# Performer attention in a graph transformer: query scores first, key scores in halves, contexts later and on both heads' columns

## The diff under test

A pair's query scores come first in each step. The key scores of the next pair are made in two halves, in the first two steps of the pair (four node tiles each), and the contexts of a pair stand in its third step, ahead of the transposes. Key scores alternate between two `expk` buffers. A context matmul streams the 130 columns of both heads, and VectorE copies the 65 columns of its own head. The exponentials of the keys, the key bias and the turning of the last norms are moved to match.

```diff
     for g in range(STEPS + 2):
         pair, s = divmod(g, NT // 2)
-        if s == 0 and g < STEPS:
-            yield "ctx", pair
-            if pair + 1 < NH // 2:
-                yield "ddk", pair + 1
         if g < STEPS:
             yield "ddq", g
+            if s < 2 and pair + 1 < NH // 2:
+                yield "ddk", g
+        if s == 2 and g < STEPS:
+            yield "ctx", pair
         if 1 <= g <= STEPS:
             yield "tr", g - 1
         if g >= 2:
             yield "at", g - 2
...
+def ddk_ahead(g):
+    pair, s = divmod(g, NT // 2)
+    return pair + 1, range(2 * s, 2 * s + 2)
...
-        expk = at("expk", [P, 2, NT, M], f32, "nat")
+        expk = [at(f"expk{n}", [P, 2, NT, M], f32, region) for n, region in enumerate(("nat", "ht"))]
...
                     if what == "ddk":
-                        ddk(g)
+                        ddk(*ddk_ahead(g))
+                        if g == 0:
+                            turn_norms(3)
                     elif what == "ddq":
+                        if s == 0:
+                            written_a(("q", pair, H - 1))
                         scores(qS, pair, s, [bank("a", ("ddq", g, j)) for j in range(2)], a_full)
...
-                                of_head = slice((DH + 1) * j, (DH + 1) * (j + 1))
                                 for m in range(MT):
-                                    context = ps[:, m * (DH + 1):(m + 1) * (DH + 1)]
+                                    context = ps[:, 2 * m * (DH + 1):2 * (m + 1) * (DH + 1)]
                                     for t in range(NT):
-                                        nc.tensor.matmul(context, expk[:, j, t, nodes(m)], V[:, t, g, of_head],
+                                        nc.tensor.matmul(context, expk[g % 2][:, j, t, nodes(m)], V[:, t, g, :],
                                                          start=t == 0, stop=False)
-                                    last = nc.tensor.matmul(context, eps_k[:].to_broadcast([P, P]), vsum[:, g, of_head],
+                                    last = nc.tensor.matmul(context, eps_k[:].to_broadcast([P, P]), vsum[:, g, :],
                                                             start=False, stop=True)
...
-                        if s and pair + 1 < NH // 2:
-                            part_ = 2 * (s - 1) + j
-                            exp_k(pair + 1, (2 * NT * part_ + 5) // 6, (2 * NT * (part_ + 1) + 5) // 6)
+                        part_ = 2 * ((s + 2) % 4) + j
+                        if part_ < 6 and NT // 2 <= g + 2 <= STEPS + 1 and g + 2 < 4 * (NH // 2):
+                            exp_k((g + 2) // 4, (2 * NT * part_ + 5) // 6, (2 * NT * (part_ + 1) + 5) // 6)
...
                             nc.vector.tensor_copy(ctx_sb[:, g % 2, j, :, :],
-                                                  ps[:, 0:MT * (DH + 1)].rearrange("p (m d) -> p m d", m=MT)).then_inc(v_empty, 1)
+                                                  ps[:, 0:2 * MT * (DH + 1)].rearrange("p (m i d) -> p m i d", m=MT, i=2)[:, :, j, :]).then_inc(v_empty, 1)
...
-                    if what == "ddq" and s == 0 and pair + 1 < NH // 2:
+                    if what == "ddq" and s == 2 and pair + 1 < NH // 2:
                         k_bias(pair + 1)
```

More of the change, by code:

```diff
@@ L85, in attention_order, with ddk_jobs @@
             yield "at", g - 2
-def ddk_jobs(pair):
-    return [("ddk", pair, s, j) for s in range(NT // 2) for j in range(2)]
+def ddk_jobs(pair, tiles=range(NT // 2)):
+    return [("ddk", pair, s, j) for s in tiles for j in range(2)]
+def ddk_ahead(g):
+    pair, s = divmod(g, NT // 2)
+    return pair + 1, range(2 * s, 2 * s + 2)
 def ring_v_attention():
@@ L94, in ring_v_attention @@
         if what == "ddk":
-            yield from ddk_jobs(g)
+            yield from ddk_jobs(*ddk_ahead(g))
+            if g == 0:
+                yield "turned", 3
         elif what != "ddq":
             yield from ((what, g, j) for j in range(2))
-            if (what, g) == ("ctx", 0):
-                yield "turned", 3
 FFN_ORDER = [("f", 0), ("f", 1), ("g", 0), ("f", 2), ("g", 1), ("f", 3), ("g", 2), ("g", 3)]
@@ L517, in scores, with ddk @@
                                 last.then_inc(full, 1)
-                def ddk(pair):
-                    for s in range(NT // 2):
+                def ddk(pair, tiles=range(NT // 2)):
+                    for s in tiles:
                         scores(kS, pair, s, [bank("v", ("ddk", pair, s, j)) for j in range(2)], v_full)
@@ L553, in mix_layer @@
                     if what == "ddk":
-                        ddk(g)
+                        ddk(*ddk_ahead(g))
+                        if g == 0:
+                            turn_norms(3)
                     elif what == "ddq":
+                        if s == 0:
+                            written_a(("q", pair, H - 1))
                         scores(qS, pair, s, [bank("a", ("ddq", g, j)) for j in range(2)], a_full)
                     else:
-                        if what == "ctx":
-                            written_a(("q", g, H - 1))
                         for j in range(2):
@@ L588, in mix_layer @@
                                 last.then_inc(v_full, 1)
-                        if (what, g) == ("ctx", 0):
-                            turn_norms(3)
                 written_v(("at", STEPS - 1, 1))
@@ L856, in exp_k @@
                         j, t = divmod(n, NT)
-                        nc.scalar.activation(expk[:, j, t, :], expk[:, j, t, :], ACT.Exp, scale=DN,
+                        nc.scalar.activation(expk[pair % 2][:, j, t, :], expk[pair % 2][:, j, t, :], ACT.Exp, scale=DN,
                                              bias=kbias[:, pair, j, t:t + 1]).then_inc(expk_done, 1)
@@ L1306, in low_parts, with ddk @@
                     last.then_inc(a_empty, 1)
-                def ddk(pair):
-                    for s in range(NT // 2):
+                def ddk(pair, tiles=range(NT // 2)):
+                    for s in tiles:
                         for j in range(2):
                             ps = job("ddk", pair, s, j)
-                            nc.vector.tensor_scalar(expk[:, j, 2 * s:2 * s + 2, :],
+                            nc.vector.tensor_scalar(expk[pair % 2][:, j, 2 * s:2 * s + 2, :],
                                                     ps.rearrange("p (t m) -> p t m", m=M), 1.0, -3.0e38, ALU.mult, ALU.max,
                                                     accum_out=kmax[:, pair, j, s:s + 1]).then_inc(v_empty, 1)
+                    if NT // 2 - 1 not in tiles:
+                        return
                     dve.wait_ge(v_empty, v0 + done(MIX_V[("ddk", pair, NT // 2 - 1, 1)]))
@@ L1347, in mix_layer @@
                     if what == "ddk":
-                        ddk(g)
+                        ddk(*ddk_ahead(g))
+                        if g == 0:
+                            take_turned(3)
                         continue
@@ L1375, in mix_layer @@
                                                     ALU.mult).then_inc(v_empty, 1)
-                    if (what, g) == ("ctx", 0):
-                        take_turned(3)
-                    if what == "ddq" and s == 0 and pair + 1 < NH // 2:
+                    if what == "ddq" and s == 2 and pair + 1 < NH // 2:
                         k_bias(pair + 1)
```

## What the kernel has to compute

```python
L, H, DH, M = (2, 8, 64, 256)
def _softmax_kernel(x, proj, is_query):
    dd = jnp.einsum('bhnd,md->bhnm', x * data_norm, proj)
    diag = 0.5 * jnp.sum(x * x, axis=-1) * data_norm ** 2
    if is_query:
        stab = jnp.max(dd, axis=-1, keepdims=True)
    else:
        stab = jnp.max(dd, axis=(-1, -2), keepdims=True)
    return ratio * (jnp.exp(dd - diag[..., None] - stab) + EPS_K)

def _linear_attention(qp, kp, v):
    k_sum = kp.sum(axis=2)
    d_inv = 1.0 / jnp.einsum('bhnm,bhm->bhn', qp, k_sum)
    ctx = jnp.einsum('bhnm,bhnd->bhmd', kp, v)
    return jnp.einsum('bhnm,bhmd,bhn->bhnd', qp, ctx, d_inv)
...
for l in range(depth):
    h = _layernorm(x, ln1_s[l], ln1_b[l])
    ...
    attn = _linear_attention(qp, kp, v)
    x = x + (attn @ Wo[l] + bo[l])
    h2 = _layernorm(x, ln2_s[l], ln2_b[l])
    ff = jax.nn.gelu(h2 @ W1[l] + b1[l]) @ W2[l] + b2[l]
    x = x + ff
```

## The kernel as it stood

| | before |
|---|---|
| median of 3 runs | 1357.81 us (1353.6 to 1362.41) |
| profiled execution | 1369.73 us, span 1367.9 us |
| mean granted TensorE clock | 0.924 |
| TensorE busy (matmul) | 1231.9 us, 90% |
| VectorE busy | 838.8 us, 61% |
| ScalarE, GpSimd busy | 317.0 us, 310.7 us |
| context matmuls (L571 and L573) | 92.0 us and 17.0 us |
| attention-times-context matmuls (L584) | 69.1 us |
| attention, first layer | about 131 to 276 us |
| attention, second layer | about 584 to 740 us |

### Profiler output for the unedited kernel

How to read it: one execution, slowest core, us unless ns; L and a number is a source line. 1 busy time by engine, 2 the same in 40 slices (tenths; PEclk the granted TensorE clock), 3 DMA queues, 4 the chain that set the end, 5 groups by cost and what they waited for, 6 DMA issues and landing times.

```text
span 1367.9 us, 16675 instructions
## 1 busy us (share of the span) xinstructions
PE 1231.9 (90%) x5960; PEld 974.0 (71%) x5960; DVE 838.8 (61%) x1705; ACT 317.0 (23%) x592; POOL 310.7 (23%) x221
## 2 busy tenths in 40 slices
PE   4789798999999989889989999998888899899795
PEld 3667798978788867678988887885444588787432
DVE  6686477479844356736657896434777514617656
ACT  4246243123011014514332321000111112011202
POOL 3240102007431420020010382421000042400306
PEclk9988699799999999978869999999999999999887
DMA  5400000002210200000010031242000011001001
GB/s 192 154 1 1 31 1 32 0 1 79 77 62 6 96 19 1 1 31 1 1 32 1 16 123 46 62 166 92 0 1 0 8 32 32 31 1 29 1 0 62
DMA packets 15930, 52.12 MB, mean 38 GB/s; under 512 B 2640, under 2 KB 3472, under 8 KB 15216
## 3 DMA queue, kind: packets, MB, share of 16 engines
q1 hardware_dynamic: 12208, 40.23, 9.0%
q10 hardware_dynamic: 3648, 10.86, 2.2%
HBM read 44.80 MB, written 6.29 MB: 37 GB/s over the span
## 4 chain that ended last, share of the span: by engine, by line
PE 57%; DVE 23%; issue 15%; ACT 3%; POOL 2%; DMA 0%; POOLq 0%; ACTq 0%; DVEq 0%
PE ps_v L571 6%; PE ps_a L415 6%; PE ps_a L417 6%; PE ps_a L416 6%; PE ps_v L415 6%; PE ps_v L416 5%; PE ps_v L417 5%; PE ps_a L673 4%; DVE f_hi L1189 4%; PE ps_v L777 2%; DVE f_lo L1191 2%; PE ps_v L584 2%; PE ps_v L513 2%; DVE qmax L1358 2%; DVE expk L1312 2%
## 5 line engine op out<-in xcount | busy, mean ns | idle before, releaser
L415 PE MATMUL ps_a<-ht_hi,w_hi 128*128 128x512 f32 x496 | 196.7, 397 | 9.6 <-DVE headmask_r L1274 7.2
L416 PE MATMUL ps_a<-ht_lo,w_hi 128*128 128x512 f32 x496 | 195.6, 394 | 0.0
L417 PE MATMUL ps_a<-ht_hi,w_lo 128*128 128x512 f32 x496 | 195.6, 394 | 0.0
L1003 POOL TENSOR_TENSOR w_lo<-stage,w_hi 128x1024 fp32r<-128x1024 f32 x58 | 148.1, 2553 | 32.3 <-issue 28.0
L802 ACT ACTIVATE work<-ps_a,col_sb 128x512 f32<-128x512 f32 x96 | 66.7, 719 | 321.6 <-PE ps_a L417 207.6
L1001 POOL CAST w_hi<-stage 128x1024 fp32r<-128x1024 f32 x58 | 68.1, 1174 | 262.7 <-PE ps_a L417 162.1
L415 PEld LDWEIGHTS ps_a<-ht_hi,w_hi 128*128 128x128 f32 x496 | 94.2, 190 | 32.4 <-DVE headmask_r L1274 7.6
L1390 DVE TENSOR_TENSOR xm<-ps_v,xm 128x512 f32<-128x512 f32 x80 | 55.2, 690 | 94.2 <-PE ps_v L417 93.8
L417 PEld LDWEIGHTS ps_a<-ht_hi,w_lo 128*128 128x128 f32 x496 | 94.5, 190 | 20.2
L415 PE MATMUL ps_v<-w_hi,ht_hi 128*128 128x512 f32 x224 | 92.5, 413 | 18.1 <-issue 10.6
L416 PEld LDWEIGHTS ps_a<-ht_lo,w_hi 128*128 128x128 f32 x496 | 94.3, 190 | 19.6
(11 more groups left out here) (198 smaller groups left out, 2217.9 us busy)
## 6 DMA issues: line engine op xcount, KB each, us to landing
stage<-wstream SPq DMA_DIRECT2D x62, 512.0 KB, 3.6
xt_d<-xt_hi SPq DMA_DIRECT2D x2, 1024.0 KB, 5.0
xt_d<-xt_lo SPq DMA_DIRECT2D x1, 2048.0 KB, 11.4
ht_hi<-xt_d ACTq DMA_DIRECT2D x1, 2048.0 KB, 9.5
ht_lo<-xt_d ACTq DMA_DIRECT2D x1, 2048.0 KB, 15.3
x_again<-x ACTq DMA_DIRECT2D x8, 256.0 KB, 4.0
out<-xm SPq DMA_DIRECT2D x8, 256.0 KB, 2.0
rows_sb<-rows ACTq DMA_DIRECT2D x2, 768.0 KB, 4.7
```

The source lines that it names most:

```text
L415: nc.tensor.matmul(ps, left[0], right[0], start=first, stop=False)
L416: nc.tensor.matmul(ps, left[0], right[1], start=False, stop=False)
L417: return nc.tensor.matmul(ps, left[1], right[0], start=False, stop=last)
L1003: nc.gpsimd.tensor_tensor(lo, stage[:, j, :], hi.bitcast(f32), ALU.subtract).then_inc(w_split, 1)
```

## Measured

Run time went down by 3.0%.

The kernel takes 1314.51 us (median of 4 runs, 1311.01 to 1320.65) against 1355.7 us before (4 runs, 1351.65 to 1362.41). The ratio is 0.9696 with a 95% interval from 0.9639 to 0.9754: 3% faster. In a later set on one chip it was 1311.54 us (4 runs) against 1356.41 us (12 runs), 45 us or 3% less; the interval on record for the ratio there is 0.9578 to 0.9719. Five of those 12 runs were slow ones at a lower granted clock; the other seven have a median of 1348.87 us, 37 us above the changed kernel.

The account below looks back on a forecast made before the run. TensorE, at times at half clock, was taken to set the pace in each layer's attention. The terms summed as 1358 - 32 - 10 - 8 + 3 = 1311 us, eased to 1315 us because some clock falls remain, range 1294 to 1338 us.

Parts of the forecast that it names:

- Five slow pairs give back 32 us: Attention contexts: five of eight pairs ran slow; if 130 streamed columns keep the clock up, 32 us return.
- The wider stream costs some 3 us: Context matmuls: 130 columns should cost 115 to 125 ns against 114 ns with 65, some 3 us over all 576.
- The later key bias gives 10 us: Pair 1's key maximum: a whole step before the bias is wanted removes VectorE's 4.79 us wait, about 10 us in two layers.
- the 8 us for the slow matmuls behind the pause: Behind pair 1's key maximum: TensorE's long pause and the slow matmuls behind it shrink, perhaps another 8 us.
- Little is gained in a steady pair: Steady pair of 29.6 us: little gain, as serial contexts and key evictions become one long TensorE and two long VectorE steps.
- the strongest way to the other side: Key-score steps wait for VectorE, the clock falls there, contexts stay at half clock and the order's gain is eaten: 1365 us.

## Looking back

### Why the prediction was right in its time and not in its shares

The main cause of the gain is TensorE's clock in the attention. In the profiled execution before, a pair's 72 context matmuls ran wholly or mostly at 1.2 GHz in five of eight pairs, 13.3 to 15.4 us instead of 8.1, with other matmuls of the attention slow beside them; in the one after, no context matmul did. The attention of the two layers fell from 145.4 and 152.4 us to 118.5 and 119.5 us, 59.8 us together, while the span fell by 57.4 us; its granted clock rose from 0.82 and 0.78 to 0.97. Of the 59.8 us, 50.8 us are matmuls that took less time, 34.2 us of them the contexts, and 9.0 us are idle time of TensorE.

What keeps the clock up is the new order. With the order alone, and contexts of 65 columns as before, the kernel took 1310.7 us, and the whole change took 1311.5 us on the same chip in a later set. The columns can do part of it by themselves: with 130 columns in the old order the kernel took 1334.2 us and the attention 259.9 us, 37.9 us less than before. Most of what the columns give the order gives too, so the two gains don't add up. Which part of the order matters, the later place of the contexts, the key scores in halves or the second key buffer, was not taken apart.

- **The time.** 1315 us was forecast with a range of 1294 to 1338 us; 1314.5 us was measured. The total is right, and luck has a part in that. The terms, 47 us together, were read from an execution of 1369.7 us but taken off the median of 1358 us. Between the profiled executions the gain was 57.4 us, more than the terms; between the medians it was 41 us (45 us in the later set), less than the terms. What the sum had too small for the profiled executions is the other matmuls of the attention: they got 16.6 us shorter, where 8 us stood for them and TensorE's long pause together. The shares below are not right.
- **Five slow pairs give back 32 us.** The size is right: the context matmuls took 109.0 us in all before and 74.8 us after, 34.2 us less. The cause given for it was the 130 columns. In the old order they do it: the attention got 37.9 us shorter by them alone, 30.0 us of it in the contexts. In the new order they gave nothing that the times show, since narrow contexts were already at full clock in all eight pairs. This is the step that failed: the prediction gave the clock of the contexts to the columns and to the order only pauses and the slow matmuls behind one.
- **The wider stream costs some 3 us.** It costs nothing that can be seen at full clock, where 16 context matmuls and two for epsilon repeat every 2.01 us with 65 and with 130 columns. At half clock the same 18 took 3.84 to 3.88 us with 65 columns and 4.04 us with 130 (in the run with pauses and 130 columns), some 5% more.
- **The later key bias gives 10 us.** The term forecast 10 us from a later key bias, since VectorE's wait for the all-reduce on GpSimd would go. That mechanism was wrong. VectorE still waits for the all-reduce, 4.56 us now against 4.79 before, and when it was made to wait right behind the key scores, 7.26 us, the kernel took 1313.5 us. TensorE computes the contexts of pair 0 over that wait now, where it stood idle before. The sum of this term and of the 8 us for the slow matmuls behind the pause, 18 us, is near what the order adds to wide columns: 21.9 us of attention (9.1 us of idle TensorE and 12.8 us of faster matmuls), 22.7 us in the medians (1334.2 less 1311.5, from two sets).
- **Little is gained in a steady pair.** Nothing is gained, and a little is lost: from one pair's contexts to the next it was 29.6 us at full clock (628.7 to 658.2 us) and is 31.2 us now (572.9 to 604.1 and on to 635.3 us).
- **The clock falls in the two steps with key scores instead (the strongest way to the other side).** It did fall there, once in each layer: a grant of 0.79 from 160 to 176 us, and eight query scores in 1.50 us ahead of the contexts at 573 us, where they take 0.94 us at full clock. VectorE's key copies hold TensorE up there. The contexts behind ran at full clock all the same: the clock had come back during the matmuls between. With 65 columns too all contexts ran at full clock. But it was close: in a second profile of the changed kernel the contexts at 574.3 us began at half clock and were back at full within their first 16 matmuls, 2.73 us instead of 1.95. The forecast loss to 1365 us did not come.

Why narrow contexts fell in the one order and not in the other was tested with a pause. In the new order with 65 columns, TensorE was made to wait, for 2.3 to 2.9 us in most pairs, ahead of the contexts. The kernel went from 1310.7 to 1407.6 us: the contexts of four pairs began at full clock and dropped to half after one group of 16, the other four were at half from the start or from inside the first group, and all eight stayed there to their end. With 130 columns the same pauses gave 1346.5 us, and in the six pairs where the contexts began at half clock or fell to it they were back at full after the first group or early in the second. So narrow contexts behind a pause lose the clock or don't get it back, and wide ones do. The old order had such pauses. In its profile TensorE idled for 1.8 us ahead of the contexts of pair 0, and ahead of those of pair 3 (at 237.6 us) it was busy for 6.13 us only of the 10 us from 225 us on; behind a pause of 0.8 us the narrow contexts of pair 2 stayed at full clock in the first layer and fell in the second. The new order puts eight score matmuls directly ahead of the contexts, with no pause. The Trainium skill, TensorE: Matmul & The Clock Gate, in the part on the HAM clock gate, has it that the throttled state is the default and activity releases it. These traces agree for wide contexts, which got back to full clock in all six pairs that were at half. They differ for narrow ones: a TensorE that was busy without a gap stayed at 1.2 GHz for 15.4 us in them. Exactly which of the matmuls ahead matter was not tried.

### What to carry to other kernels

Look at how much of a "busy" TensorE is spent at half clock, stretch by stretch, and at what stands ahead of the stretches with matmuls of few columns: a short pause there can cost far more than its own length. Put such matmuls directly behind matmuls with more columns, as the eight of 256 columns here, and lay them over another engine's wait. Where more columns don't lengthen the step from one matmul to the next (2.01 us for 18 here, with 65 and with 130), they can bring the clock back. They are insurance for an order with pauses; in the order without, the times show no gain from them.

### What the hardware showed that was not expected

- A fp32 matmul with its own 128x128 weights is paced alike with 65 and 130 columns at full clock: 2.01 us for 18 of the profile's matmuls, of which each one in the kernel makes two. At half clock 18 took 3.84 to 3.88 us with 65 columns and 4.04 us with 130.
- Narrow matmuls can lose the clock without a gap between them: in the second layer of the kernel before, pair 2's contexts ran 16 at full clock (1.97 us), behind a pause of 0.8 us, fell inside the next group (3.12 us) and took 3.62 us a group from there.
- Pauses ahead of the contexts, eight in a run and most of them 2.1 to 2.9 us, cost 97 us with 65 columns and 35 us with 130.
- The same kernel before ran from 1332.93 to 1374.55 us in one set, at granted clocks of 0.951 and 0.921, while the new order with wide columns stayed within 9.6 us in one set and 5.4 us in the other. In which pairs the clock falls may differ from run to run of the kernel before; it has one trace only, which can't show it.
- In the changed kernel the first all-reduce on GpSimd behind weight splitting began 7.1 us after VectorE's last maximum had begun (144.59 and 151.69 us), and the next one 0.4 us after (174.65 and 175.03 us). Why the first is late was not tested.
